# Adding the four outputs of the grouped attention layer before its last projection, instead of inside it

**Profile.** How to read it: one execution, slowest core, us unless ns; L and a number is a source line. 1 busy time by engine, 2 the same in 40 slices (tenths; PEclk the granted TensorE clock), 3 DMA queues, 4 the chain that set the end, 5 groups by cost and what they waited for, 6 DMA issues and landing times.

```text
span 754.0 us, 19274 instructions
## 1 busy us (share of the span) xinstructions
PE 717.7 (95%) x5805; PEld 569.8 (76%) x5805; DVE 555.3 (74%) x2563; ACT 619.1 (82%) x2572; POOL 354.7 (47%) x428
## 2 busy tenths in 40 slices
PE   6989999999999999999999999999999999899996
PEld 5777877778877777877777676778786877687774
DVE  6566676766766766676998888898979897667664
ACT  4987887877887877777998989998989898877774
POOL 5563543434654333434464757655454544333331
PEclk9999999999999999999999999999999999999999
DMA  7395665655676555535776788776677777745553
GB/s 219 106 271 168 186 189 174 188 160 180 217 226 208 179 162 162 168 127 175 218 242 195 236 263 248 216 231 215 205 230 220 214 219 229 211 156 169 169 168 126
DMA packets 182919, 147.88 MB, mean 196 GB/s; under 512 B 13632, under 2 KB 145824, under 8 KB 182816
## 3 DMA queue, kind: packets, MB, share of 16 engines
q1 hardware_dynamic: 182160, 146.59, 63.1%
q10 hardware_dynamic: 656, 0.06, 0.1%
HBM read 79.48 MB, written 67.11 MB: 194 GB/s over the span
## 4 chain that ended last, share of the span: by engine, by line
PE 69%; DVE 12%; ACT 7%; issue 7%; DMA 2%; SPq 1%; POOL 1%; ACTq 0%
PE ps_p L513 13%; PE ps_p L515 12%; PE ps_p L514 12%; PE ps_o L663 10%; PE ps_s L622 10%; ACT probs L833 5%; PE ps_y L513 4%; DVE probs L1007 3%; PE ps_y L514 2%; PE ps_y L515 2%; DVE ps_s L990 2%; DVE o_hl L1018 2%; PE ps_o L670 2%; PE ps_s L633 2%; DMA probsT<-blocks 1%
## 5 line engine op out<-in xcount | busy, mean ns | idle before, releaser
L833 ACT ACTIVATE probs<-ps_s,nmax 128x128 f32<-128x128 f32 x1024 | 367.9, 394 | 108.5 <-DVE nmax L990 94.4
L469 POOL TENSOR_TENSOR probs<-probs,rden 128x512 f32<-128x512 f32 x252 | 262.4, 1042 | 369.3 <-DVE rden L1001 367.8
L990 DVE CUSTOM_DVE_ANT_0 ps_s<-ps_s,bias 128x128 f32<-128x128 f32 x768 | 199.5, 322 | 112.5 <-issue 112.5
L833 ACT ACTIVATION_READ_ACCUMULATOR probs<-ps_s,nmax 128x1 f32 x1024 | 237.1, 234 | 0.0
L1007 DVE STREAM_TRANSPOSE probs<-probs 128x512 f32<-128x512 f32 x252 | 174.2, 691 | 1.4 <-POOL probs L469 1.4
L622 PEld LDWEIGHTS ps_s<-k_sb,q_sb 64*128 64x128 f32 x1536 | 93.3, 188 | 35.0 <-ACT probs L833 22.8
L663 PE MATMUL ps_o<-probsT,v_sb 128*64 128x128 f32 x1504 | 102.8, 279 | 13.8 <-issue 6.9
L622 PE MATMUL ps_s<-k_sb,q_sb 64*128 64x128 f32 x1536 | 111.6, 285 | 1.1 <-ACT probs L833 0.9
L990 DVE DVE_READ_ACCUMULATOR2_ANT nmax<- 128x1 f32 x768 | 108.2, 141 | 0.0
L663 PEld LDWEIGHTS ps_o<-probsT,v_sb 128*64 128x64 f32 x1504 | 80.7, 137 | 31.4 <-issue 18.0
L513 PE MATMUL ps_p<-c_hl,w_hl 128*128 128x512 f32 x192 | 78.6, 409 | 6.9 <-DVE nk L940 6.0
(11 more groups left out here) (123 smaller groups left out, 1143.8 us busy)
## 6 DMA issues: line engine op xcount, KB each, us to landing
blocks<-probs SPq DMA_DIRECT2D x252, 256.0 KB, 2.6
probsT<-blocks SPq DMA_DIRECT2D x504, 128.0 KB, 2.9
raw<-in_raws SPq DMA_DIRECT2D x29, 256.0 KB, 3.8
raw<-in_raws SPq DMA_DIRECT2D x24, 192.0 KB, 3.2
xT<-in_x SPq DMA_DIRECT2D x4, 256.0 KB, 4.4
out_x<-xT SPq DMA_DIRECT2D x4, 256.0 KB, 3.3
v_sb<-in_rows ACTq DMA_DIRECT2D x1, 49.5 KB, 3.2
tok_i<-in_tokens ACTq DMA_DIRECT2D x1, 1.5 KB, 2.9
```

Of the source, the lines that this page charges most:

```text
L469: pool.tensor_tensor(p, p, rden[:, n % 4, :].unsqueeze(1).unsqueeze(3).to_broadcast([P, NB32, 4, BL]), ALU.mult).then_inc(norm_done, 1)
L833: last = act.activation(dst, src, ACT.Exp, scale=scale, bias=nmax[:, n % 4, j:j + 1], accum_out=den[:, n % 4, j:j + 1])
L990: last = dve.tensor_tensor_reduce(sc, sc, bias[:, layer, :], 1.0, FAR, ALU.add, ALU.min, nmax[:, n % 4, j:j + 1])
```

**Old kernel.**

| what | value |
|---|---|
| time before, median of 3 | 757.11 us (754.2 to 762.03) |
| the profiled execution | 755.81 us, its span 754.0 us |
| PE busy | 717.7 us (95%) |
| weight loads (PEld) busy | 569.8 us (76%) |
| ACT busy | 619.1 us (82%) |
| DVE busy | 555.3 us (74%) |
| POOL busy | 354.7 us (47%) |
| granted TensorE clock | 0.997 |
| chain that ended last | PE 69%, DVE 12%, ACT 7%, issue 7%, DMA 2% |

**Computes.**

```python
x = _L0_xattn_ref(x, ctx, mask_1, mask_0, ...)     # wide
x = _L1_xattn_ref(x, ctx, mask_1, mask_0, ...)     # wide
x = _L2_xattn_ref(x, ctx, wq, wk, wv, wo, norm_w)  # grouped
x = _L3_xattn_ref(x, ctx, mask_1, mask_0, ...)     # wide

def _L2_xattn_ref(x, cond, wq, wk, wv, wo, norm_w):
    xn = rmsnorm(x, norm_w)
    q = (xn @ wq).reshape(B, T, 16, 8)
    k = (cond @ wk).reshape(B, S, 4, 8)
    v = (cond @ wv).reshape(B, S, 4, 8)
    qg = q.reshape(B, T, 4, 4, 8)                  # g, r, d
    scores = einsum('btgrd,bsgd->bgrts', qg, k) / sqrt(8)
    attn = softmax(scores)
    out = einsum('bgrts,bsgd->btgrd', attn, v).reshape(B, T, 128)
    return x + out @ wo
```

**Patch.** The row blocks of v are written between zeros: for each sequence and key/value head, 24 columns of zeros, the 8 columns of v, 24 of zeros. With r the window of 32 columns starts 8·r columns earlier, so the output of r lands on rows 8·r to 8·r+7 of its head's 32, zeros elsewhere. VectorE copies the first output to SBUF (`no_sum`) and adds the next three to it; the sum of all four holds the 128 rows in the order of wo. ScalarE takes its upper part, GpSimd the rest, and three passes with the plain wo make the output, one slot later than before for all groups but the last. v is projected with 32 columns for each sequence in place of 128. One of the three raw weight tiles of this layer falls away, and GpSimd clears the new tile of v once at the start.

```diff
@@ -19,6 +19,7 @@
 KV, RD = 4, 8
 REP = HEADS // KV
+VPAD = P // KV - RD
@@ -48,7 +49,7 @@
 NB32 = P // BL
 PR, PTR, DR = 8, 6, 8
-TLAG, OLAG, YLAG = 2, 7, 2
+TLAG, OLAG, YLAG, NYLAG = 2, 7, 2, 3
 EARLY, WARM, ENDING = 24, 14, 4
@@ -128,7 +129,7 @@
         put(f - 1, "nq", ng, 1)
         put(weigh_at("n", ng, 0) - 3, "nv", ng)
-        put(weigh_at("n", ng, REP - 1) + YLAG, "ny", ng)
+        put(weigh_at("n", ng, REP - 1) + (NYLAG if ng < NG - 1 else YLAG), "ny", ng)
     return found
@@ -155,7 +156,7 @@
     for g in range(1, G):
         items += [(16 * (g - 1) + 5 + 2 * k, "c", g, k) for k in range(KT)]
-    items += [(20 + 4 * i, "n", i) for i in range(3)]
+    items += [(20 + 4 * i, "n", i) for i in range(2)]
     for layer in range(1, WIDE):
@@ -184,10 +185,14 @@
 NH_NTH = numbered(("nk", "nq"))
 Y_NTH = numbered(("y",))
-O_NTH = {}
+O_NTH, WO_NTH = {}, {}
 for _n in sorted(UNITS):
     for _unit in UNITS[_n]:
         O_NTH[_unit] = len(O_NTH)
+        if _unit[0] == "w":
+            WO_NTH[_unit] = len(WO_NTH)
+NSUM = {weigh_at("n", ng, REP - 1) + 2: ng for ng in range(NG)}
@@ -249,12 +254,16 @@
         flags_sb = sb("flags_sb", [P, 2])
-        nw_hl = sb("nw_hl", [P, 2, 12, P], F32R)
+        nw_hl = sb("nw_hl", [P, 2, 8, P], F32R)
         nk = sb("nk", [P, 2, KV, NT], F32R)
         nq = sb("nq", [P, REP, NT], F32R)
         nh = sb("nh", [P, 512], F32R)
-        nv = sb("nv", [P, NB, P])
-        no_hl = sb("no_hl", [P, REP, 2, NT], F32R)
+        nv = sb("nv", [P, NB, KV, 2 * VPAD + RD])
+        no_sum = sb("no_sum", [P, NT])
+        no_hl = sb("no_hl", [P, 2, NT], F32R)
         nxs = sb("nxs", [P, 2, NT], F32R)
@@ -288,6 +297,7 @@
         written, crossed = [sem(f"written{i}") for i in range(PR // 2)], [sem(f"crossed{i}") for i in range(PTR // 2)]
         o_ready, o_hi, o_lo = sem("o_ready"), sem("o_hi"), sem("o_lo")
+        no_hi, no_lo = sem("no_hi"), sem("no_lo")
         made, nh_hi, used = sem("made"), sem("nh_hi"), [sem(f"used{i}") for i in range(PRING)]
@@ -452,6 +462,7 @@
             pool.memset(ones[:, :], 1.0).then_inc(ident_ready, 1)
             pool.memset(nk[:, :, :, :].bitcast(F32), 0.0).then_inc(cleared, 1)
+            pool.memset(nv[:, :, :, :], 0.0).then_inc(cleared, 1)
@@ -495,10 +506,17 @@
                         .then_inc(diag_ready, 1)
+            def n_lower(ng):
+                pool.wait_ge(no_hi, ng + 1)
+                pool.tensor_tensor(no_hl[:, 1, :], no_sum[:, :], no_hl[:, 0, :].bitcast(F32), ALU.subtract)\
+                    .then_inc(no_lo, 1)
             for n in range(FIRST - 5, LAST):
                 for j in range(len(RAW)):
                     if RAW[j][0] == n and on_pool(j):
                         lower(j)
+                if n in NSUM:
+                    n_lower(NSUM[n])
                 if n in NSQ:
@@ -584,9 +602,10 @@
                 for b in range(NB):
                     for k in range(KT):
-                        mm = three(bank_of("nv", ng)[:, b * P:(b + 1) * P],
+                        of = slice(k * KV * RD, (k + 1) * KV * RD)
+                        mm = three(bank_of("nv", ng)[:, b * KV * RD:(b + 1) * KV * RD],
                                    (c_hl[:, 0, k, tok(ng * NB + b)], c_hl[:, 1, k, tok(ng * NB + b)]),
-                                   (nw_hl[:, 0, 6 + k, :], nw_hl[:, 1, 6 + k, :]), k == 0, k == KT - 1)
+                                   (nw_hl[:, 0, 6, of], nw_hl[:, 1, 6, of]), k == 0, k == KT - 1)
                 mm.then_inc(made, 1)
@@ -604,11 +623,9 @@
             def ny_piece(ng):
                 wait_bank(pe, "ny", ng)
-                pe.wait_ge(o_lo, O_NTH["n", ng, REP - 1] + 1)
-                for r in range(REP):
-                    mm = three(bank_of("ny", ng)[:, 0:NT], (nw_hl[:, 0, 8 + r, :], nw_hl[:, 1, 8 + r, :]),
-                               (no_hl[:, r, 0, :], no_hl[:, r, 1, :]), r == 0, r == REP - 1)
-                mm.then_inc(made, 1)
+                pe.wait_ge(no_lo, ng + 1)
+                three(bank_of("ny", ng)[:, 0:NT], (nw_hl[:, 0, 7, :], nw_hl[:, 1, 7, :]),
+                      (no_hl[:, 0, :], no_hl[:, 1, :]), True, True).then_inc(made, 1)
@@ -668,7 +685,8 @@
                         for h in range(KV):
                             mm = pe.matmul(ps[32 * h:32 * h + 32, tok(b)].rearrange("p (i q) -> p i q", i=NB32),
-                                           nv[:, b, 32 * h:32 * h + 32], probsT[:, (first + b) % PTR, :, h, :],
+                                           nv[:, b, h, VPAD - RD * p:VPAD - RD * p + 32],
+                                           probsT[:, (first + b) % PTR, :, h, :],
                                            start=True, stop=True)
...
@@ -798,19 +816,22 @@
                 if ng:
                     act.wait_ge(o_ready, O_NTH["n", ng - 1, REP - 1] + 1)
-                sign_used(act.activation(nv[:, :, :], bank_of("nv", ng)[:, 0:NT].rearrange("p (b n) -> p b n", b=NB),
-                                         ACT.Copy), "nv", ng)
-            def o_upper(kind, s, p):
-                act.wait_ge(o_ready, O_NTH[kind, s, p] + 1)
-                if kind == "w":
-                    if s or p > 1:
-                        act.wait_ge(y_ready, Y_NTH[("y", s, p - 2) if p > 1 else ("y", s - 1, p + 6)] + 1)
-                    act.activation(o_hl[:, p % 2, 0, :], o_bank(kind, s, p)[:, :], ACT.Copy).then_inc(o_hi, 1)
                 else:
-                    if s:
-                        wait_made(act, "ny", s - 1)
-                    act.activation(no_hl[:, p, 0, :], o_bank(kind, s, p)[:, 0:NT], ACT.Copy).then_inc(o_hi, 1)
+                    act.wait_ge(cleared, 2)
+                sign_used(act.activation(nv[:, :, :, VPAD:VPAD + RD], bank_of("nv", ng)[:, 0:NB * KV * RD]
+                                         .rearrange("p (b h d) -> p b h d", b=NB, h=KV), ACT.Copy), "nv", ng)
+            def o_upper(s, p):
+                act.wait_ge(o_ready, O_NTH["w", s, p] + 1)
+                if s or p > 1:
+                    act.wait_ge(y_ready, Y_NTH[("y", s, p - 2) if p > 1 else ("y", s - 1, p + 6)] + 1)
+                act.activation(o_hl[:, p % 2, 0, :], o_bank("w", s, p)[:, :], ACT.Copy).then_inc(o_hi, 1)
+            def n_upper(ng):
+                act.wait_ge(o_lo, O_NTH["n", ng, REP - 1] + 1)
+                if ng:
+                    wait_made(act, "ny", ng - 1)
+                act.activation(no_hl[:, 0, :], no_sum[:, :], ACT.Copy).then_inc(no_hi, 1)
@@ -835,8 +856,11 @@
             for n in range(FIRST - 5, LAST):
-                for unit in UNITS.get(n - 1, ()):
-                    o_upper(*unit)
+                for kind, s, p in UNITS.get(n - 1, ()):
+                    if kind == "w":
+                        o_upper(s, p)
+                if n in NSUM:
+                    n_upper(NSUM[n])
                 for piece in PIECES.get(n - 1, ()):
@@ -1013,13 +1037,19 @@
             def o_lower(kind, s, p):
-                dve.wait_ge(o_hi, O_NTH[kind, s, p] + 1)
                 if kind == "w":
+                    dve.wait_ge(o_hi, WO_NTH[kind, s, p] + 1)
                     dve.tensor_tensor(o_hl[:, p % 2, 1, :], o_bank(kind, s, p)[:, :], o_hl[:, p % 2, 0, :].bitcast(F32),
                                       ALU.subtract).then_inc(o_lo, 1)
+                    return
+                dve.wait_ge(o_ready, O_NTH[kind, s, p] + 1)
+                o = o_bank(kind, s, p)[:, 0:NT]
+                if p == 0:
+                    wait(dve, no_lo, s)
+                    dve.tensor_copy(no_sum[:, :], o).then_inc(o_lo, 1)
                 else:
-                    dve.tensor_tensor(no_hl[:, p, 1, :], o_bank(kind, s, p)[:, 0:NT], no_hl[:, p, 0, :].bitcast(F32),
-                                      ALU.subtract).then_inc(o_lo, 1)
+                    dve.wait_ge(o_lo, O_NTH[kind, s, p - 1] + 1)
+                    dve.tensor_tensor(no_sum[:, :], o, no_sum[:, :], ALU.add).then_inc(o_lo, 1)
@@ -1107,7 +1137,6 @@
     wk, wq, wv, wo = (stacked(name) for name in ("Wk", "Wq", "Wv", "Wo"))
     nwq = a["L2_xattn_wq"].reshape(C, KV, REP, RD)
-    nwo = a["L2_xattn_wo"].reshape(KV, REP, RD, C)
     ctx = a["ctx_2048"].reshape(B * T, KT, P).transpose(2, 1, 0)
@@ -1127,14 +1156,12 @@
             for r in range(REP):
                 raws[j, :, r * P:(r + 1) * P] = spread(nwq[:, :, r].reshape(C, KV * RD), 4)
-        elif of[0] == 1:
+        else:
             for k in range(KT):
                 part = slice(k * P, (k + 1) * P)
                 raws[j, :, k * P:(k + 1) * P] = spread(a["L2_xattn_wk"][part], 4)
-                raws[j, :, (KT + k) * P:(KT + k + 1) * P] = spread(a["L2_xattn_wv"][part], 1)
-        else:
-            for r in range(REP):
-                raws[j, :, r * C:(r + 1) * C] = spread(nwo[:, r].reshape(KV * RD, C).T, 1).T
+                raws[j, :, KT * P + k * KV * RD:KT * P + (k + 1) * KV * RD] = a["L2_xattn_wv"][part]
+            raws[j, :, 3 * P:4 * P] = a["L2_xattn_wo"]
     arrays = {
```

(2 more changed lines are left out.)

**After the run.** Run time went down by 1.3%.

The changed kernel takes 748.16 us (median of 4 runs, 746.86 to 749.28), the kernel before beside it 757.81 us. The ratio is 0.9873 with a 95% interval of 0.9845 to 0.9902: 1.3% faster, 9.65 us by the medians. In a later set of runs the same changed kernel took 745.54 us against 756.82 us, ratio 0.9826 (0.9784 to 0.9867).

What follows compares the result with a forecast made beforehand. TensorE's work, broken by short waits, was taken as the path, ScalarE nearest behind. 8.6 us of removed passes, with possible losses to waits, gave 8 us net: 749 us, range 743 to 756; faster by over 1% 0.5.

Steps and rivals of the forecast that it cites:

- The passes, put at 8.6 us: Output projection on TensorE: nine of twelve passes removed in each of eight groups, 72 passes 0.12 us apart, worth 8.6 us.
- Nothing for the narrower projection of v: v projection on TensorE: keeps its 96 matmuls and weight loads; no gain put down for its narrower columns.
- ScalarE, relieved by more than TensorE and so no new limit: ScalarE loses 24 roundings, 9.5 us, and perhaps half of eight v copies, 1.7 us, so it shouldn't take over.
- the sooner free bank: Bank `ps_o`: VectorE no longer waits for ScalarE's rounding first, so the bank comes free sooner; no size given.
- the 20 us in which TensorE idles in the stretch stay: Grouped slots, 340 to 700 us: TensorE's 20 us of idle time stay, and part of the gain may turn into them.
- The new chain VectorE, ScalarE, GpSimd: Last group's last projection: may wait a microsecond for VectorE, ScalarE and GpSimd in turn.
- the half microsecond taken from VectorE's 0.42 us for that shape: GpSimd's eight added subtractions: put at half a microsecond each, where it is busy for 187 of 360 us.
- The slower outcome foreseen: GpSimd's subtraction delays transposition and DMA; TensorE starves 1 to 2 us eight times, 760 us; slower by over 1%: 0.05.
- 8 us net: Whole kernel: 8.6 us from TensorE, part of which may turn into idle time or a last-group wait.

**Why the prediction was right in its size, and what it missed.**

**The main cause.** The kernel became 9.65 us faster mainly because the change takes nine of twelve passes of 128 x 256 out of each group's output projection, in a stretch where TensorE is busy for 340.1 of 360 us and its issue time is the path. In the steady middle of that stretch one group took 38.55 us before and takes 36.60 us, 1.95 us less: 1.17 us of TensorE's busy time and 0.78 us of its idle time. Taking out the passes alone in the kernel before shortened it by 1.09 us, putting them back alone into the changed kernel lengthened it by 0.98 us: half of the gain or a little more. The rest is two things. Making the output projection one slot later is worth 0.68 us by itself in the kernel before. The roundings that ScalarE made ahead of VectorE on the same bank, put back with VectorE waiting for them, cost 0.29 us. With passes and roundings put back, 37.88 us were left, and the kernel before with nothing but the later slot has 37.87 us, so the other parts of the change together come to nothing in the middle; none of them was run by itself. The sum from there: 0.68 + 0.99 (passes, with the roundings in) + 0.29 = 1.96 us.

The shares of the two smaller parts depend on the order in which the parts are taken. With the passes first, the period goes from 38.55 to 37.46 us; with all the rest but the slot, to 37.42 us; with the slot, to 36.60 us. In that order the passes are worth 1.09 us, all the rest without the slot 0.04 us, and the slot 0.82 us. The passes have about 1 us in either.

**The passes, put at 8.6 us: right.** Eight groups at 0.98 to 1.09 us are 7.8 to 8.7 us, an estimate from the middle of the stretch. The distance between starts (0.119 us) and not a matmul's duration in the trace (0.28 us) gave the right size.

**Nothing for the narrower projection of v: right.** Its matmuls write 32 columns instead of 128 and still start 0.11 us apart, as before. In the timelines, before and then after:

```profile
360.34 0.28 PE L514 MATMUL ps_p<-nw_hl,c_hl 128*128 128x128 f32 x1
360.45 0.27 PE L515 MATMUL ps_p<-nw_hl,c_hl 128*128 128x128 f32 x1
```

```profile
361.49 0.26 PE L533 MATMUL ps_p<-nw_hl,c_hl 128*128 128x32 f32 x1
361.60 0.26 PE L531 MATMUL ps_p<-nw_hl,c_hl 128*128 128x32 f32 x1
```

Each has its own weight load of 128 columns, and the pace was the same with 32 columns behind it as with 128. That the load sets it is a reading of these rows; no run changed the load. The Trainium skill, "TensorE: Matmul & The Clock Gate", section "LDWEIGHTS (loading the stationary operand)", has a weight load take its number of columns divided by 1.2, in nanoseconds, 107 ns for 128 as an estimate by that page. The 0.11 us between starts agree; the profile gives each load a duration of 0.19 us, so they overlap.

**ScalarE, relieved by more than TensorE and so no new limit: right, but it wasn't worth anything as work.** The same 24 operations of 0.4 us put back on ScalarE without anybody waiting for them cost 0.07 us for each group. With VectorE waiting for them on the bank they cost 0.29 us. TensorE's idle time in a group is then 1.11 us against 0.88. The prediction named the sooner free bank and gave it no term.

**The step that failed: "the 20 us in which TensorE idles in the stretch stay".** They didn't: 19.9 us became 15.9. The diff makes the projection one slot later for seven of eight groups, behind a q projection that stood behind it, and VectorE's addition moves along; the prediction gave this no term. TensorE's wait for VectorE's subtraction of nk (the grouped keys' lower part, read from the bank that TensorE needs next) fell from 0.82 to 0.28 us in each group, and no other of TensorE's waits in the group fell by as much. With the slot moved alone, and all twelve passes in place, it fell to 0.25 us; these 0.57 us are most of the 0.68 us that this move is worth.

The traces show how. The twelve passes, 1.43 us, stood ahead of the scores of a grouped slot, and VectorE, waiting for these scores, then worked with hardly a pause through its subtraction of nk. With the passes behind the scores VectorE's wait for them fell from 1.94 to 0.51 us, it had 0.93 us to spare before nk, and TensorE made the passes in time in which it would have waited. How much of it VectorE's moved addition of 0.39 us adds stays open: no run separates the place of the passes from the place of the addition.

**The new chain VectorE, ScalarE, GpSimd.** The wait of about a microsecond foreseen for the last group is there, 1.2 us. GpSimd's subtraction takes 0.74 us, not the half microsecond taken from VectorE's 0.42 us for that shape. The slower outcome foreseen was another one: GpSimd's subtraction waits for ScalarE's rounding, delays a normalisation, and TensorE starves at the weighing for 1 to 2 us in each group. It did not come. In the trace of the changed kernel GpSimd never waits for a rounding (the first is done at 399.2 us, the subtraction starts at 401.0 us), and TensorE waits once for a turned block while grouped slots are mixed in, 1.7 us, as it did before (1.8 us). VectorE's waits for the normalisation rose from 1.4 to 3.2 us in all of that stretch.

What the subtraction could delay is the output projection itself. With the projection at its old slot in the changed kernel all eight wait for it, 3.3 us together, TensorE's wait for nk is about 0.6 us, and the kernel takes 756.25 us, by the median not measurably faster than before. The time for one group in the middle is still 1.13 us shorter than before (37.42 us), and the whole grouped stretch, by VectorE's fifth to eleventh update of a wide block, 6.3 us (412.8 against 419.1 us), so the slot decides whether the gain shows in the time, not whether there is one.

**Why the total came near.** Forecast were 8 us net. The slot (0.68 us in each group) and the hand-over (0.29 us), which had no term, came on top of the passes, and 12.8 us went in the whole grouped stretch of the two profiled executions. Against that, the changed kernel's was 1.2 us behind at the start and lost 2.8 us at the end, and the medians differ by 9.65 us, in the second set of runs by 11.3 us. The number was near partly by luck: gain and loss that weren't foreseen offset each other.

**What to carry to other kernels.**

Count a removed matmul by the distance between starts, and fewer columns as nothing where the starts stay as far apart, as here with a load of 128 columns before each. When a change also moves a piece in a fixed order, price the move by itself: what stood behind the piece at its old place and now comes sooner, and which engine and bank hang on that? And where start and end of a kernel vary by as much as the effect, a period in its steady middle separates parts that medians can't.

**What the runs showed of the hardware.**

**The ends vary, and the granted clock with them.** At the end TensorE waits for the last turned block from HBM: 1.77 us in the trace before, 3.04 us in the first of the changed kernel, 3.28 us in its second. In that first one the granted clock then fell to about half, 2.4 to 1.2 GHz. The busy times in stretches of 2 us, the clock being the third figure from the end:

```profile
727.00:729.00 2.00, 0.00 (x0) 0.00 (x0) 1.47 (x3) 1.90 (x10) 1.15 (x2) 1.00 0.94 267
729.00:731.00 2.00, 1.05 (x17) 0.88 (x17) 0.00 (x0) 0.00 (x0) 0.74 (x1) 1.00 1.07 226
731.00:733.00 2.00, 2.00 (x10) 1.66 (x9) 0.69 (x1) 0.60 (x1) 0.00 (x0) 0.59 1.05 337
733.00:735.00 2.00, 2.00 (x17) 1.67 (x17) 0.69 (x1) 0.60 (x1) 0.00 (x0) 0.56 0.20 73
735.00:737.00 2.00, 2.00 (x27) 1.54 (x23) 0.69 (x1) 0.60 (x1) 0.00 (x0) 1.00 0.00 0
```

An idle stretch doesn't always bring it. The same kernel idles for 2.97 us at 641 us in its first trace with no fall, and for 2.96 us at 642 us in its second with a fall to 0.57 behind it, which is part of the 3.6 us by which the grouped stretches of these two traces differ. The ten traces kept, of all kernels run, each have this idle stretch, 2.96 or 2.97 us long; the clock fell behind it in seven of them. The Trainium skill, "TensorE: Matmul & The Clock Gate", section "What's actually happening", calls the slow phase at a kernel's start variable from run to run; here a fall in mid-kernel varies likewise.

Left open: whether the longer wait for the last block belongs to the faster kernels. It was 1.8 to 2.4 us in the four traces with twelve passes and 2.9 to 3.4 us in the six with three, one or two executions each, and nothing was run on it. If it does, part of what the shorter middle gains is given back there.
